# Three-layer cross network on eight cores: where the first half of layer 3 stands, how its quarters are cut, and which engine makes two casts

**Trace summary.** How to read it: one execution, slowest core, us unless ns; L and a number is a source line. 1 busy time by engine, 2 the same in 40 slices (tenths; PEclk the granted TensorE clock), 3 DMA queues, 4 the chain that set the end, 5 groups by cost and what they waited for, 6 DMA issues and landing times.

```text
span 92.4 us, 1716 instructions; the slowest of 8 cores (92.1 to 92.4 us)
## 1 busy us (share of the span) xinstructions
PE 86.8 (94%) x538; PEld 66.3 (72%) x538; DVE 67.4 (73%) x216; ACT 50.3 (54%) x159; POOL 64.1 (69%) x74
## 2 busy tenths in 40 slices
PE   5978999999999999999999999999999999999760
PEld 5953554554888888888887887887888787878550
DVE  5349946873488997997986995995971869998111
ACT  3540387700884785586487489289280748830210
POOL 1288899999059889588688678869955292889000
PEclk9999999999999999999999999999999999999999
DMA  1999999999981000000000000000000000000000
GB/s 38 185 200 275 297 323 302 372 311 318 347 309 49 4 0 0 4 14 0 0 4 7 0 0 0 0 0 4 0 0 7 0 0 7 0 4 0 7 14 7
DMA packets 3521, 7.88 MB, mean 85 GB/s; under 512 B 682, under 2 KB 1130, under 8 KB 3384
## 3 DMA queue, kind: packets, MB, share of 16 engines
q1 hardware_dynamic: 3460, 7.69, 27.6%
q10 hardware_dynamic: 52, 0.08, 0.2%
HBM read 7.67 MB, written 0.10 MB: 84 GB/s over the span
## 4 chain that ended last, share of the span: by engine, by line
PE 73%; POOL 11%; DVE 5%; DMA 3%; issue 3%; ACT 2%; POOLq 1%; DVEq 0%; ACTq 0%
PE vbank L294 8%; PE vbank L296 8%; PE vbank L295 8%; PE sbank L292 7%; PE sbank L291 7%; PE sbank L290 7%; PE Sbank L264 7%; PE l1bank L264 6%; PE l1bank L332 5%; POOL prod L570 4%; DMA xrow<-xrows 3%; DVE acc L505 3%; PE Sbank L312 2%; POOL sel L601 2%; POOL sel L599 2%
## 5 line engine op out<-in xcount | busy, mean ns | idle before, releaser
L505 DVE SCALAR_TENSOR_TENSOR acc<-vbank,xcol,acc 128x128 f32<-128x128 f32 x168 | 46.0, 344 | 8.0 <-PE vbank L296 7.8
L408 ACT ACTIVATE prod<-sbank,xcol 128x128 f32<-128x128 f32 x128 | 36.2, 369 | 19.3 <-PE sbank L292 19.0
L570 POOL TENSOR_TENSOR prod<-prod,prod 128x512 f32<-128x512 f32 x24 | 30.9, 1289 | 9.0 <-ACT prod L408 6.7
L294 PE MATMUL vbank<-w1h,x1l 128*128 128x512 f32 (+1 forms) x37 | 15.8, 428 | 0.0
L296 PE MATMUL vbank<-w1l,x1h 128*128 128x512 f32 (+1 forms) x37 | 14.1, 381 | 0.0
L295 PE MATMUL vbank<-w1h,x1h 128*128 128x512 f32 (+1 forms) x37 | 14.1, 380 | 0.0
L560 POOL TENSOR_TENSOR w1l<-w1raw,w1h 128x512 fp32r<-128x512 f32 (+1 forms) x10 | 12.1, 1249 | 0.3 <-ACT w1h L364 0.3
L290 PE MATMUL sbank<-w1h,x1h 128*128 128x512 f32 x29 | 11.7, 405 | 0.0
L292 PE MATMUL sbank<-w1h,x1l 128*128 128x512 f32 x29 | 11.4, 394 | 0.0
L291 PE MATMUL sbank<-w1l,x1h 128*128 128x512 f32 x29 | 11.4, 392 | 0.0
L583 POOL TENSOR_TENSOR prod<-prod,acc 128x256 f32<-128x256 f32 x7 | 5.2, 738 | 6.3 <-DVE acc L505 6.3
(11 more groups left out here) (62 smaller groups left out, 113.2 us busy)
## 6 DMA issues: line engine op xcount, KB each, us to landing
w1raw<-w SPq DMA_DIRECT2D x9, 256.0 KB, 8.2
w2raw<-w SPq DMA_DIRECT2D x4, 512.0 KB, 13.9
xd<-xdiag SPq DMA_DIRECT2D x1, 1280.0 KB, 11.8
w0pair<-w SPq DMA_DIRECT2D x3, 256.0 KB, 6.8
w2raw<-w SPq DMA_DIRECT2D x1, 448.0 KB, 15.8
w1raw<-w SPq DMA_DIRECT2D x1, 192.0 KB, 8.9
xcol<-xcols SPq DMA_DIRECT2D x1, 156.0 KB, 8.5
w0pair<-w SPq DMA_DIRECT2D x1, 128.0 KB, 2.9
```

What stands on the lines that cost most here:

```text
L294: pe.matmul(out, l, wh, start=True, stop=False)
L408: op = act.activation(out[:, e * M:(e + 1) * M], sbank[k % RING][:, e * M:(e + 1) * M], ACT.Copy, scale=xcol[:, j * F + f + e:j * F + f + ...
L505: op = dve.scalar_tensor_tensor(a, src, x, a, ALU.mult, ALU.add)
L570: pool.tensor_tensor(p[:, :], o[:, :], p[:, :], ALU.add).then_inc(adds_done[j], 1)
```

**Timings so far.**

| what | value |
|---|---|
| time, median of 3 runs (lowest to highest) | 94.22 us (94.17 to 94.52) |
| profiled execution: its own time / its span | 94.21 / 92.4 us |
| busy PE / DVE / ACT / POOL | 86.8 / 67.4 / 50.3 / 64.1 us |
| chain that ended last, shares of PE / POOL / DVE | 73% / 11% / 5% |
| idle of PE before layer 1's matmuls (L264), by POOL w0sym L554 | 0.4 us |
| granted TensorE clock, all 40 slices | 9 tenths or more |

**Reference program.**

```python
x0 = inputs                                   # (512, 39, 16)
xk = inputs
for W in (f0, f1, f2):                        # 39*39, 128*39, 128*39 rows, 128 columns
    z = jnp.einsum('bfd,bgd->bfgd', x0, xk).reshape(b, f * g, d)
    cur = jnp.einsum('bpd,pm->bmd', z, W)
    outs.append(cur)
    xk = cur
result = jnp.sum(jnp.concatenate(outs, axis=1), axis=-1)
```

**Change tried.** The state sum of tile 6 and the first half of layer 3 stand behind the last pass of tile 7, in the place of the dummy matmuls, and with them the store of tile 6's sum, the first copy and the adds of the half. The second half writes another bank (vbank 0), and each quarter signals its own end. The second half's 39 matmuls are dealt to the four quarters as 8, 9, 11 and 11 (10, 10, 10 and 9 before), in turns. At the start, the casts of the selection matrices for shifts 4 to 6 go from GpSimd to ScalarE, ahead of the base copy; GpSimd then makes the four filter sums (w0sym) one after the other.

```diff
@@ -59,23 +59,24 @@
 V_OPS = [sum(PIECES[i][1] for _, i in V_STEPS[:k]) for k in range(len(V_STEPS) + 1)]
 RING = 3
 W2_LOADS = [(i, min(i + 2, NG)) for i in range(0, NG, 2)]
-WARM, WARM_LAST, WARM_COLS = 40, 40, 128
+WARM, WARM_COLS = 40, 128
 
 
 SHIFTED = [(0, t) for t in range(-1, PT)] + [(1, t) for t in range(-1, PT)]
 SHIFT_AT = {item: u for u, item in enumerate(SHIFTED)}
 AHEAD = 5
-SEL_PARTS = [(-1, 0), (0, 1), (1, 4), (4, PT)]
-SYM_AFTER = [[], [], [0], [1, 2, 3]]
+SEL_PARTS = [(-1, 0), (0, 1), (1, 4)]
+SEL_BY_ACT = (4, PT)
+SYM_AFTER = [[], [], [0, 1, 2, 3]]
 X_PARTS = [(0, SEL + N // 2), (SEL + N // 2, SEL + N)]
 X1L_AT = {(1, 1): 1}
 Y1_AT = {(2, 1): 1}
-SUM_AT = {(j + 1, 6): j for j in range(TILES - 1)}
-STORE_AT = {(j + 1, 9): j for j in range(TILES - 1)}
+SUM_AT = {(j + 1, 6): j for j in range(TILES - 2)}
+STORE_AT = {(j + 1, 9): j for j in range(TILES - 2)}
 QUADS = 4
+QUAD_F = [[10, 10, 10, 9], [8, 9, 11, 11]]
+QUAD_OF = [[quad for r in range(max(counts)) for quad in range(QUADS) if r < counts[quad]] for counts in QUAD_F]
 BH = B // 2
-Y3_AT = (6, 2)
-Y3_SUM_AT = (6, 6)
 
 ADDS = [[(g, g - 1) for g in range(1, len(groups))] for groups in S_OF]
 A_TILES = [j for j in range(TILES) if "a" in KINDS[j]]
@@ -138,7 +139,7 @@
         Sbank = ps("Sbank")
 
         Sbanks = [[l1bank if j in (0, 2) else Sbank, sbank[1]] for j in range(TILES)]
-        y3bank = l1bank
+        y3bank = [l1bank, vbank[0]]
         l1out = [l1bank[:, :], Sbank[:, :]]
         shift_banks = [vbank[0], sbank[0], vbank[1], sbank[1], vbank[2], sbank[2]]
 
@@ -149,6 +150,7 @@
         head_ready = sem("head_ready")
         rest_ready = sem("rest_ready")
         sel_ready = sem("sel_ready")
+        sel_act_ready = sem("sel_act_ready")
         shift_full = sem("shift_full")
         base_ready = sem("base_ready")
         w0_loaded = [sem(f"w0_loaded{i}") for i in range(len(W0_PARTS))]
@@ -176,7 +178,7 @@
         x2_ready = sem("x2_ready")
         S_full = sem("S_full")
         S_stored = sem("S_stored")
-        y3_full = sem("y3_full")
+        y3_full = [sem(f"y3_full{quad}") for quad in range(QUADS)]
         y3_first = sem("y3_first")
         y3_summed = sem("y3_summed")
         y_stored = sem("y_stored")
@@ -245,6 +247,8 @@
                     pe.wait_ge(rest_ready, (k + 1) * HEADS // NB)
                 if k == 0 and t in [a for a, _ in SEL_PARTS]:
                     pe.wait_ge(sel_ready, 2 * ([a for a, _ in SEL_PARTS].index(t) + 1))
+                if (k, t) == (0, SEL_BY_ACT[0]):
+                    pe.wait_ge(sel_act_ready, 2)
                 if u >= len(shift_banks):
                     was = SHIFTED[u - len(shift_banks)]
                     if was[1] < 0:
@@ -321,17 +325,17 @@
 
                 for part in range(len(W2_LOADS)):
                     pe.wait_ge(w2_loaded[part], 16)
-                if half:
-                    pe.wait_ge(y3_summed, QUADS - 1)
                 for f in range(F):
                     if half == 0 and f == 0:
                         pe.wait_ge(S_stored, TILES // 2)
                     if half == 1 and f in [f0 for f0, _ in S_PARTS[-1]]:
                         pe.wait_ge(S_stored, TILES + [f0 for f0, _ in S_PARTS[-1]].index(f))
-                    quad = f % QUADS
-                    mm = pe.matmul(y3bank[BH * quad:BH * (quad + 1), 0:M], S[:, f, half * BH:(half + 1) * BH],
-                                   w2raw[:, cols(f, 1)], start=(f < QUADS), stop=(f >= F - QUADS))
-                mm.then_inc(y3_full, 1)
+                    quad = QUAD_OF[half][f]
+                    last = f == F - 1 - QUAD_OF[half][::-1].index(quad)
+                    mm = pe.matmul(y3bank[half][BH * quad:BH * (quad + 1), 0:M], S[:, f, half * BH:(half + 1) * BH],
+                                   w2raw[:, cols(f, 1)], start=(f < QUADS), stop=last)
+                    if last:
+                        mm.then_inc(y3_full[quad], 1)
 
             pe.wait_ge(zeros_ready, 1)
             keep_warm(vbank[0], WARM)
@@ -347,13 +351,11 @@
                 scores(j, i)
                 if (j, i) in SUM_AT:
                     sum_d(SUM_AT[j, i])
-                if (j, i) == Y3_AT:
-                    fields_to_y3(0)
-
+
+            sum_d(TILES - 2)
+            fields_to_y3(0)
             pe.wait_ge(s_done, len(S_STEPS))
-            keep_warm(sbank[0], WARM_LAST)
             sum_d(TILES - 1)
-
             fields_to_y3(1)
 
         @block.scalar
@@ -381,8 +383,8 @@
                     act.activation(S[:, f0:f1, j * BT:(j + 1) * BT], S_in(j, part), ACT.Copy).then_inc(S_stored, 1)
 
             def first_y3(half):
-                act.wait_ge(y3_full, half + 1)
-                act.activation(y3s[:, half, :], y3bank[0:BH, 0:M], ACT.Copy).then_inc(y3_first, 1)
+                act.wait_ge(y3_full[0], half + 1)
+                act.activation(y3s[:, half, :], y3bank[half][0:BH, 0:M], ACT.Copy).then_inc(y3_first, 1)
 
             def wait_until_free(j, g):
 
@@ -418,6 +420,9 @@
             act.wait_ge(x_loaded[0], 16)
             head_x(0)
             head_x(1)
+            act.wait_ge(gap_ready, 2)
+            act.activation(sel_out(0, *SEL_BY_ACT), sel_in(*SEL_BY_ACT), ACT.Copy).then_inc(sel_act_ready, 1)
+            act.activation(sel_out(REST_ROW, *SEL_BY_ACT), sel_in(*SEL_BY_ACT), ACT.Copy).then_inc(sel_act_ready, 1)
             copy_base(0)
             act.wait_ge(x_loaded[1], 16)
             head_x(2)
@@ -437,8 +442,8 @@
                     scale(j, i)
                 if (j, i) in STORE_AT:
                     store_S(STORE_AT[j, i])
-                if (j, i) == Y3_SUM_AT:
-                    first_y3(0)
+            store_S(TILES - 2)
+            first_y3(0)
             store_S(TILES - 1)
             first_y3(1)
 
@@ -471,11 +476,12 @@
 
             def sum_y3(half):
                 for quad in range(1, QUADS):
+                    dve.wait_ge(y3_full[quad], half + 1)
                     if quad == 1:
                         dve.wait_ge(y3_first, half + 1)
                     else:
                         dve.wait_ge(y3_summed, half * (QUADS - 1) + quad - 1)
-                    dve.tensor_tensor(y3s[:, half, :], y3bank[BH * quad:BH * (quad + 1), 0:M], y3s[:, half, :],
+                    dve.tensor_tensor(y3s[:, half, :], y3bank[half][BH * quad:BH * (quad + 1), 0:M], y3s[:, half, :],
                                       ALU.add).then_inc(y3_summed, 1)
 
             def scale_and_sum(j, i):
@@ -541,9 +547,8 @@
                     rest_x1(X1L_AT[j, i])
                 if (j, i) in Y1_AT:
                     sum_y1(Y1_AT[j, i])
-                if (j, i) == Y3_SUM_AT:
-                    sum_y3(0)
             fold_last()
+            sum_y3(0)
             sum_y3(1)
 
         @block.gpsimd
```

**After the run.** The kernel now needs 3.7% less time.

| | before | after |
|---|---|---|
| ratio of times, 95% interval | 1 | 0.9629 [0.9602, 0.9655] |
| profiled execution: its own time / its span | 94.21 / 92.4 us | 90.54 / 88.8 us |
| busy PE / DVE / ACT / POOL | 86.8 / 67.4 / 50.3 / 64.1 us | 85.0 / 67.2 / 51.6 / 63.5 us |
| score passes begin (slowest core) | 22.36 us | 22.14 us |
| last state sum begins | 85.96 us | 82.56 us |

The ratio times 94.22 us gives 90.7 us: 3.5 us saved.

What follows compares the result with a forecast made beforehand. The prediction took TensorE to set the pace in the last two tiles, with everything behind its last pass waiting for the last state. 94.2 - 2.9 - 0.4 - 0.25 gave about 90.7 us, range 90.0 to 91.7.

Steps and rivals of the forecast that it cites:

- the main term: End of tile 7: layer 3's first half replaces the dummy matmuls, so the last state sum starts near 83.0, saving 2.9 us.
- The main cause: Tile 6: layer 3's first half holds the score passes 2.4 us; TensorE later fills 2.4 us with dummy matmuls.
- The last state sum: Behind the last pass: starts near 83.0 instead of 85.96 us, 2.9 us saved; last state ready at 82.5 to 83.0.
- VectorE's 0.9 us in tile 6: Tile 6: the first half's adds keep VectorE from tile 6's sums 0.9 us more, delaying GpSimd and the last state.
- State sum of tile 6: Tile 7: leaving the score passes, it lets them end about 0.4 us earlier; it then runs behind the last pass.
- The end: Layer 3's second half: eleven matmuls cost 0.2 us more, but only two adds, 0.6 us, remain; net 0.4 us saved.
- The start: Layer 1: casts fit ScalarE's 1.31 us idle; second matmul can start earlier, third waits for VectorE's product; 0.25 us counted.
- The rival: Last state keeps its time, set by VectorE and GpSimd; casts delay the base copy 0.7 us: 94.9 us; slower: chance 0.02.

**Why the prediction was right, and where its terms were off.**

The forecast was 90.7 us with 0.96 for faster; measured 0.9629 of 94.22 us, that is 90.7 us. The mechanism of the main term held; that the sum came out to the tenth is in part luck, since a term that was too small and one that was too large nearly cancelled.

*The main cause, as forecast.* The first half of layer 3 stood inside the score passes of tile 6, held them for about 2.4 us, and was paid for again at the end, where TensorE spent 2.41 us on dummy matmuls and 0.63 us idle until the last state came. Put in the place of the dummies, it fills that wait with work that must be done anyway. The dummies themselves were not on the path: TensorE still idled behind them. With this move alone, casts and quarters as before, the kernel took 91.49 us, 0.9705 [0.9686, 0.9725] of the time before: 2.8 us of the 3.5. On each of its eight cores, as on each core of the kernel after, the last state sum began 60.4 us after the first score pass; before it was 63.6 us.

*The last state sum, forecast 2.9 us earlier, and 0.25 us more by the start.* It began 3.40 us earlier (85.96 to 82.56 us). The forecast had TensorE through with its work at 82.9 us and then a short wait for the last state until 83.0 us; in fact TensorE ran through without a wait, so the dummies and the idle time went whole (2.41 + 0.63 = 3.04 us); 0.22 us came from the earlier start of the passes, and 0.14 us lies in pieces that were not followed. Without the start it is 3.17 us on every core, where the forecast had 2.9.

*VectorE's 0.9 us in tile 6 as part of the sum.* The forecast counted on it to bring the last state in time. In the kernel before it mattered, but less than the wait looked: with only the copy and the adds moved behind the last pass, the time fell by 0.44 us (0.9953 [0.9937, 0.9968]). GpSimd was 1.0 us earlier, and then VectorE's sums of tile 7, held by the late passes, ended last. Once the passes were early it mattered not at all: with three such adds put back into tile 6 of the kernel after, the ratio was 0.9632 beside 0.9629, and the last state sum began as long after the first score pass as without them. So this is no term of its own beside the 2.9 us.

*State sum of tile 6.* The forecast moved it out of the passes and back in behind them, at no net gain. With it back inside tile 7 the ratio was 0.9629, the same. The trace shows a small gain that the times do not resolve: with the sum inside tile 7, TensorE idled 0.2 us for the last state, and the last state sum began 60.59 us after the first score pass instead of 60.42, on all eight cores.

*The end, forecast 0.4 us saved: the failed step.* The step said that with quarters 0 and 1 finishing early only two adds would remain behind the last matmul, and that the longer quarter would cost 0.2 us. The second half's matmuls did take longer (2.71 us instead of 2.49), but that was not on the path. What sets the end is a chain that begins with quarter 0's last matmul: copy, then all three adds, one after the other. The shorter quarter 0 brought that chain forward by 0.44 us (copy at 85.49 instead of 85.93 us in a kernel with even quarters and the same start of the half). And each add now also waits for its quarter's signal, so the three took 1.07 us instead of 0.93, and the first began 0.10 us behind the copy's end instead of 0.03. From the start of the half to the end of the last add: 3.78 us before, 3.96 with the signals and even quarters, 3.52 after: 0.44 gained by the cut, 0.18 lost to the signals, 0.26 saved. By the ratios the cut is worth 0.3 us with the casts on ScalarE (0.9660 to 0.9629, intervals that overlap) and 0.66 us with the casts on GpSimd (0.9705 to 0.9635, intervals apart); 0.44 us lies between.

*The start, forecast 0.25 us.* The step put two casts from GpSimd into ScalarE's idle time, so that layer 1 can start earlier, and counted little for it because the third layer-1 matmul waits for a product that VectorE starts behind other work. That reason was right: on the slowest core this matmul's weight load waited 0.77 us for the product. Its size depends on the core. Without the casts' move seven of eight cores had spans of 88.7 to 88.9 us and the slowest 89.0; with it the medians of the dies were 88.5 and 88.4 us, the slowest core still 88.8. In times the casts brought 0.06 us with uneven quarters (0.9635 to 0.9629) and 0.42 us with even ones (0.9705 to 0.9660), each with intervals of about 0.2 us to either side. In the four traces with these casts on ScalarE the latest core began its score passes at 22.14 to 22.52 us, in the four with them on GpSimd at 22.35 to 22.68 us; the median cores are clearly apart, at 21.75 to 22.04 against 22.18 to 22.29 us. How much the casts are worth to the slowest core stays open between nothing and 0.4 us.

*The rival*, a last state that keeps its time because VectorE and GpSimd set it, with late casts, at 94.9 us, did not occur: the last state came 3.35 us earlier (85.90 to 82.42 us), and the base copy was at 6.00 us, 5.92 before.

**What to carry to other kernels.**

Work that depends on nothing late belongs into the wait that ends the kernel, not into the loop whose pace decides how late that wait ends; dummy work on the busiest engine marks the place, and its length plus the idle time behind it says about what can be won there: 3.04 us here, where the last state sum came 3.17 us earlier. When one releaser in a join is made faster, look at once for who came second: here 1.0 us on GpSimd was worth 0.44 us, since VectorE was that close behind. On eight cores a gain counts only as far as the slowest core has it, so read a start that depends on arrivals on all cores.

**What the runs showed of the hardware.**

*A further wait costs each of the small adds about 0.07 us.* Three dependent adds of 32x128 took 0.93 us with one wait each and 1.07 us with two; the chain shows 0.09 us between one add and the next in the kernel after, 0.02 us before. The first half's adds took 1.07 us as well, though its matmuls had ended 0.39 us ahead of them (82.63 and 83.02 us).

*VectorE and GpSimd delay each other at the start.* In the kernel after, VectorE's two subtractions of 39x256, both inputs in SBUF, took 0.75 us on a core where GpSimd then waited for a filter load, and 1.29 us on the slowest core, where it ran its sums. On core 5, where one sum of 117x256 began inside the subtractions, it was GpSimd that took longer, 0.90 us instead of 0.73. Timeline of core 1:

```profile
7.88 0.75 DVE L455 TENSOR_TENSOR xhl<-xrow,xhl 39x256 fp32r<-39x256 f32 x2
8.60 1.53 POOL L559 TENSOR_TENSOR w0sym<-w0pair 117x256 f32<-117x256 f32 x2 [0.78 <-DMA w0pair<-w]
8.66 0.69 DVE L463 TENSOR_TENSOR z<-sbank,base 117x512 f32<-117x512 f32 x1
...
9.43 0.42 PEld L268 LDWEIGHTS l1bank<-z,w0sym 117*128 117x128 f32 x2 [0.25 <-DVE z L463]
```

Timeline of core 2, the slowest:

```profile
7.13 1.83 POOL L559 TENSOR_TENSOR w0sym<-w0pair 117x256 f32<-117x256 f32 x2 [0.29 <-DMA w0pair<-w]
...
7.95 1.29 DVE L455 TENSOR_TENSOR xhl<-xrow,xhl 39x256 fp32r<-39x256 f32 x2
...
9.27 0.69 DVE L463 TENSOR_TENSOR z<-sbank,base 117x512 f32<-117x512 f32 x1
...
10.01 0.30 PEld L268 LDWEIGHTS l1bank<-z,w0sym 117*128 117x128 f32 x2 [0.77 <-DVE z L463]
```

In the kernel before, where GpSimd made its casts and sums there on every core, they took 1.29 to 1.53 us. The change took the casts away, and where the filters had landed the sums moved into their place and held VectorE as long: on core 2 the weight load of layer 1's third matmul waited 0.77 us for the product behind, on core 1 0.25 us. The Trainium skill, "SBUF — State Buffer", section "Who interferes with whom", says that a VectorE instruction with two SBUF inputs contends with a GpSimd instruction that reads SBUF. These rows agree, with 0.54 us between the two cores; no run here took GpSimd's work away by itself.
